# VectorE's small steps dealt out between the products and scans of a Mamba and mixture-of-experts layer

## The chip, the cores and the metric

The kernel runs on one core of a Trainium2 chip. The metric is the device time of one execution in microseconds. A core has TensorE (PE; its weight loads are shown as PEld), VectorE (DVE), ScalarE (ACT), GpSimd (POOL) and SyncE (SP), which here only issues transfers. Each engine works through its own list of instructions in order; semaphores tie the lists together.

## What is computed

Eight sequences of 512 tokens with 128 channels go through two blocks, each with a layer norm in front and a gated residual behind. Batch element i is "batch i" below.

```python
h = layernorm(x) * (1 + ca) + sa
x = x + ga * mamba(h)          # projections, softplus delta, scan, gate
h = layernorm(x) * (1 + cb) + sb
x = x + gb * moe(h)            # 8 experts and a shared one

def step(h, inp):              # inside mamba, over 512 tokens
    d_t, u_t, b_t, c_t = inp
    dA = exp(d_t[..., None] * A)
    h = h * dA + (d_t * u_t)[..., None] * b_t[:, None, :]
    return h, einsum('bdn,bn->bd', h, c_t)

router_probs = softmax(flat @ router_w + router_b)
topk_probs, topk_idx = top_k(router_probs, 2)
weights = zeros_like(router_probs).at[arange(T)[:, None], topk_idx].add(topk_probs)
```

The scan has 256 channels times 16 states. Everything is float32; the expert up-projection splits its factors into high and low parts and adds three products.

## The kernel before

The order of work is written out by hand, with no scheduler. Each engine's program calls `slots(b, a, n, m)` once for each slot i: **b** = batch i is scanned; **a** = batch i-1 goes through gate, output projection, router, experts; **n** = batch i+1 gets its convolution, projections and `delta`; **m** = batch i+2 gets its first layer norm. Two short slots come before slot 0, and a `tail` after slot 7 finishes batch 7. Slots 1 to 5 have all four roles, slot 0 has no a, slot 6 no m, slot 7 neither n nor m.

A scan is cut into 16 **units** of two states by 512 tokens. For a unit, VectorE makes the product `scan_input` (L1198, into the only PSUM buffer `IN`; reads `bc` and `du`, both in SBUF) and runs `scan` (L1207; reads `decay` in SBUF and `IN` in PSUM; writes one of four `state` buffers). ScalarE makes `decay` (L886). GpSimd's `readout` (L433) multiplies a state by C; it waits for the product of the next unit, so that it runs beside the next scan. TensorE's `y_add` (L516) adds the read-out state into PSUM; `scan` of unit u waits for `y_add` of unit u-4.

Between units, VectorE does the rest: for a, `gate_y` (L1217), `residual` (L1227) with the statistics of the second norm, `x1hat` (L1245), `split_h2` (L1311, the low part that the expert products wait for), `logits`, the ranking `top2`, and `finish` (L1316, which adds the residual for the output). For m, `stats` and `xhat` (L1159). For n, `make_delta` (L1171 to L1180) and `delta_x` (L1187). Steps in a row that use each other's result have a semaphore wait between them.

TensorE's list for a: `g_transpose` after `gate_y`, `out_proj`, filler transposes, `x1_transpose`, router, 18 `up` groups (L646 to L648, in three PSUM banks, so that the fourth waits for the first `gelu`), `y_add` of unit 3, `weights_transpose` (L655; waits for the ranking), then `down` (L678) and `mix_add` (L688) with `y_add` and, after `down` 4, `x_transpose` of m. ScalarE's list: 18 `gelu` (L1015), `weights_out` (L1008), `softplus_log` (L958, for which `make_delta` waits), then `mix_scaled` (L981) among decays; `skip_term` of n (L917) waits for `delta`. The next slot's `gate_y` waits for the last `y_add`.

## Time and profile before

| | |
|---|---|
| time, median of 3 runs | 691.35 us (687.95 to 692.08) |
| time of the profiled execution | 692.83 us |
| its span | 691.1 us |
| busy share PE / DVE / ACT / POOL | 87% / 87% / 70% / 46% |
| start of slots 1 to 7 (the `gate_y` of each) | 111.49, 188.29, 263.85, 339.39, 415.00, 490.55, 567.48 us |
| `gate_y` of the tail | 636.09 us |

The profile is of one execution. A row of the timeline gives start, duration, engine, line, what is written from what, and in brackets the idle time of the engine ahead of it with the instruction that ended it. Instructions of an engine overlap a little, so the cost of one is the distance between starts.

### The profile page before, as it was taken

The page shows a single profiled execution, that of the slowest core. Times are in us where ns is not written, and L with a number is a line of the kernel's source. Part 1 is how long each engine was busy: PE and PEld are TensorE (multiplying, and loading weights), DVE is VectorE, ACT ScalarE, POOL GpSimd, SP SyncE. Part 2 cuts the span into 40 slices and gives each one's busy share as a digit, 9 for nine tenths or more (in the row PEclk, how much of TensorE's full clock was granted, in tenths as well). Part 3 has the DMA queues.
Part 4 walks back from the last instruction along what each step waited for, and adds up shares of the span by engine and source line. Part 5 has one row for each costly group of instructions (what it writes and reads, how often), then busy time and mean ns, then how long its engine had stood idle before and what let it go on. Part 6 is the DMA issues. An engine that isn't in the chain of part 4 may idle for free.

```text
span 691.1 us, 9751 instructions
## 1 busy us (share of the span) xinstructions
PE 603.8 (87%) x3646; PEld 472.4 (68%) x3646; DVE 598.5 (87%) x713; ACT 486.4 (70%) x861; POOL 320.2 (46%) x171
## 2 busy tenths in 40 slices
PE   6776378999899999999999998999999957998897
PEld 4234344789466965788577956797578946698686
DVE  5399999999999999999999999999997999797416
ACT  3588643899579984999389966999389923973360
POOL 1026556445644556445553655446543664464000
PEclk9978579999999999999999999999999968999999
DMA  7324234314432235133431343223521442220000
GB/s 218 133 115 141 121 138 144 119 62 158 169 105 110 90 130 195 62 123 123 172 121 62 123 160 135 84 100 124 169 108 67 177 154 74 110 77 16 1 1 15
DMA packets 26704, 77.85 MB, mean 113 GB/s; under 512 B 3025, under 2 KB 17570, under 8 KB 18466
## 3 DMA queue, kind: packets, MB, share of 16 engines
q1 hardware_dynamic: 26178, 76.82, 31.0%
q8 instruction: 28, 0.46, 0.3%
q10 hardware_dynamic: 480, 0.43, 0.2%
q14 instruction: 18, 0.15, 0.1%
HBM read 74.61 MB, written 2.62 MB: 112 GB/s over the span
## 4 chain that ended last, share of the span: by engine, by line
PE 46%; DVE 25%; ACT 18%; issue 7%; POOL 2%; DMA 1%; DVEq 0%; POOLq 0%; ACTq 0%
DVE state L1207 12%; PE psum L516 7%; ACT decay L886 6%; DVE psum L1198 6%; PE psum L545 6%; PE psum L678 5%; ACT gT_mix L981 5%; PE psum L646 5%; PE psum L648 4%; PE psum L647 4%; PE psum L663 2%; PE psum L567 2%; POOL state L433 1%; ACT L867 1%; PE psum L594 1%
## 5 line engine op out<-in xcount | busy, mean ns | idle before, releaser
L433 POOL TENSOR_TENSOR state<-state,bc 128x1024 f32<-128x1024 f32 x127 | 300.1, 2363 | 298.1 <-DVE psum L1198 298.1
L1207 DVE TENSOR_TENSOR_SCAN state<-decay,psum 128x1024 f32<-128x1024 f32 x128 | 292.2, 2283 | 22.1 <-PE psum L516 9.6
L886 ACT ACTIVATE decay<-delta,a_neg 128x511 f32<-128x511 f32 x256 | 166.7, 733 | 10.4 <-DVE state L1207 10.3
L516 PE MATMUL psum<-ident,state 128*128 128x128 f32 x1024 | 141.7, 286 | 28.8 <-POOL state L433 28.8
L1198 DVE TENSOR_TENSOR psum<-bc,du 128x1024 f32<-128x1024 f32 x128 | 157.6, 1231 | 4.8 <-DVE state L1207 0.5
L516 PEld LDWEIGHTS psum<-ident,state 128*128 128x128 f32 x1024 | 122.9, 148 | 51.0 <-POOL state L433 38.8
L678 PE MATMUL psum<-down_w,h 128*128 128x128 f32 x896 | 109.9, 276 | 0.0
L678 PEld LDWEIGHTS psum<-down_w,h 128*128 128x128 f32 x896 | 104.4, 192 | 5.3 <-issue 5.3
L1015 ACT ACTIVATE h<-psum,vec 128x512 f32<-128x512 f32 x144 | 97.0, 689 | 2.9 <-PE psum L648 1.4
L981 ACT ACTIVATE gT_mix<-psum,w 128x128 f32<-128x128 f32 x224 | 65.3, 400 | 8.0 <-PE psum L688 6.4
L545 PE MATMUL psum<-h_sb,conv_in_wT 128*128 128x512 f32 x128 | 62.8, 639 | 9.2 <-ACT h_sb L896 9.2
L646 PE MATMUL psum<-h_hi,up_hi 128*128 128x512 f32 x144 | 59.3, 412 | 11.2 <-DVE h_lo L1311 5.8
L648 PE MATMUL psum<-h_hi,up_lo 128*128 128x512 f32 x144 | 57.7, 401 | 0.0
L647 PE MATMUL psum<-h_lo,up_hi 128*128 128x512 f32 x144 | 57.6, 400 | 0.0
L545 PEld LDWEIGHTS psum<-h_sb,conv_in_wT 128*128 128x128 f32 x128 | 25.4, 208 | 36.6 <-issue 27.1
L646 PEld LDWEIGHTS psum<-h_hi,up_hi 128*128 128x128 f32 x144 | 27.5, 191 | 20.8 <-ACT h L1015 8.5
L688 PE MATMUL psum<-ident,gT_mix 128*128 128x128 f32 x224 | 34.0, 274 | 2.9 <-ACT gT_mix L981 2.9
L965 ACT ACTIVATE g_soft<-psum 128x1024 f32<-128x1024 f32 x8 | 8.2, 1026 | 40.0 <-PE psum L587 40.0
L648 PEld LDWEIGHTS psum<-h_hi,up_lo 128*128 128x128 f32 x144 | 27.4, 191 | 6.7
L647 PEld LDWEIGHTS psum<-h_lo,up_hi 128*128 128x128 f32 x144 | 27.6, 191 | 6.0
L688 PEld LDWEIGHTS psum<-ident,gT_mix 128*128 128x128 f32 x224 | 26.0, 142 | 4.6 <-ACT gT_mix L981 4.6
L907 ACT ACTIVATE du<-psum,vec 128x512 f32<-128x512 f32 x16 | 10.8, 681 | 25.4 <-PE psum L545 23.3
(151 smaller groups left out, 664.1 us busy)
## 6 DMA issues: line engine op xcount, KB each, us to landing
...
```

What stands on the lines that cost most here:

```text
L433: pool.tensor_tensor(state[:, u % STATE_RING, :, :], state[:, u % STATE_RING, :, :], bc[:, pair % BC_RING, 1, first:first + NU, :], ALU.mu ...
L516: last = nc.tensor.matmul(Y[q][:, t * P:(t + 1) * P], state[:, u % STATE_RING, s, t * P:(t + 1) * P], ident[:, :], start=False, stop=(u in ...
L545: last = nc.tensor.matmul(A[q], conv_in_wT[:, q, k, :], h_sb[:, k:k + L], start=(k == 0), stop=(k == KC - 1))
L646: nc.tensor.matmul(bank, high, h2_hi[:, :], start=True, stop=False)
L647: nc.tensor.matmul(bank, high, h2_lo[:, :], start=False, stop=False)
L648: nc.tensor.matmul(bank, low, h2_hi[:, :], start=False, stop=True).then_inc(up_done, 1)
L678: last = nc.tensor.matmul(A[j % 2][:, e * DM:(e + 1) * DM], h1[:, (group * EG + e) * HQ + q, ts], down_w[:, group * EG + e, q, :], start=( ...
L886: last = nc.scalar.activation(decay[:, r, s, 1:L], delta[:, b.p, q, 1:L], ACT.Exp, scale=a_neg[:, q, k:k + 1])
L981: last = nc.scalar.activation(mix[:, j % 2, e, :], A[j % 2][:, e * DM:(e + 1) * DM], ACT.Copy, scale=w9[:, t, group * EG + e:group * EG + ...
L1015: nc.scalar.activation(h1[:, m, :], UP_RING[m % 3], ACT.Gelu, bias=vec[:, bias:bias + 1]).then_inc(gelu_done, 1)
L1198: nc.vector.tensor_tensor(IN, bc[:, pair % BC_RING, 0, first:first + NU, :], du[:, b.p, q:q + 1, :].broadcast_to([P, NU, L]), ALU.mult).th ...
L1207: nc.vector.tensor_tensor_scan(state[:, u % STATE_RING, :, :].rearrange("p n t -> p (n t)"), decay[:, u % DECAY_RING, :, :].rearrange("p n ...
```

## The change

VectorE's program for a slot is written anew as `scan_slots`. The steps for m and n that stood in blocks are cut up, and most stand singly between a product and its scan. Statistics of the first norm (`bn_x`) are taken one slot earlier, into a buffer of their own (`bn_in`), and `aggr_x`, `make_rstd` and `xhat` follow at the start of the next slot; in slot 0 both happen. `finish` moves to after the first scan of the next slot; SyncE's output store and residual load follow it there, and its load of x comes later. The ranking compares each probability with the others scaled by 1 or 1 - 2^-24 and so takes three passes over 256 numbers where it took five. TensorE does `y_add` of unit 3 after the third `up`, and `x_transpose` ahead of `down` 2.

```diff
+            def store(a):
+                sp.wait_ge(out_done, a.i + 1)
+                sp.dma_start(out[a.i].rearrange("(t p) d -> p t d", p=P),
+                             out_sb[:, :, :]).then_inc(out_stored, 16)
+
             def slots(b, a, n, m):
-                first_batch = n and isinstance(n.i, int) and n.i == 0
-                if m and first_batch:
+                if m and not b and n:
                     sp.wait_ge(xT_done, m.i)
                     load_x(m)
+                if a and a.i > 0:
+                    store(Batch(a.i - 1, 1 - a.p))
+                if a:
+                    load_residual(a)
...
-                if m and n and not first_batch:
-
-                    load_x(m)
                 if b:
                     load_bc(b, 2)
                     load_bc(b, 3)
-                if n:
-                    load_bc(n, 0)
+                if b and m and m.i + 1 < B:
+                    sp.wait_ge(xT_done, m.i + 1)
+                    load_x(Batch(m.i + 1, 1 - m.p))
                 if b and is_last(b):
                     sp.wait_ge(xT_done, B)
                     load_residual(b)
-                if a:
-                    sp.wait_ge(out_done, a.i + 1)
...
-                if b and not is_last(b):
-
-                    load_residual(b)
-                if n:
+                if n:
+                    load_bc(n, 0)
                     load_bc(n, 1)
...
+                if m and (a or not b):
+                    make_rstd(0, stats_done, rstd_eps, rstd_done, m)
                 for u in range(UN - 1):
                     if b:
                         readout(b, u)
+                    if m and b and not a and u == 1:
+                        make_rstd(0, stats_done, rstd_eps, rstd_done, m)
                     if a and u == 2:
                         make_rstd(1, stats2_done, rstd2_eps, rstd2_done, a)
-                    if m and u == 5:
-                        make_rstd(0, stats_done, rstd_eps, rstd_done, m)
...
-                    for k in range(M_UP):
+                for k in range(M_UP):
+                    if a:
                         up(a, n, k)
-                if b:
-                    y_add(b, 3)
+                    if b and k == 2:
+                        y_add(b, 3)
...
                 for u in range(8, UN - 2):
+                    if m and u == 8:
+                        x_transpose(m, n, a)
                     for j in MIX_AT[u]:
                         if a and j + 2 < DOWNS:
                             down(a, j + 2)
                         if a:
                             mix_add(a, j)
-                    if m and u == 10:
-                        x_transpose(m, n, a)
...
+            def bn_x(m, t):
+                if t == 0:
+                    dve.wait_ge(x_in, 16 * m.i + 16)
+                    if m.i > 0:
+                        dve.wait_ge(stats_done, m.i)
+                nc.vector.bn_stats(bn_in[:, t, :], x_sb[:, t, :]).then_inc(bn_done, 1)
...
+            def xhat(m, t):
+                dve.wait_ge(rstd_done, m.i + 1)
+                step = nc.vector.tensor_scalar(x_sb[:, t, :], x_sb[:, t, :],
+                                               mean_var[:, 0, t, 0:1], rstd[:, 0, t:t + 1],
+                                               ALU.subtract, ALU.mult)
+                if t == NT - 1:
+                    step.then_inc(xhat_done, 1)
...
+            def stats2(a):
+                x1_tile = residual_tile(a)
                 dve.wait_ge(x1_done, a.i + 1)
                 for t in range(NT):
                     last = nc.vector.bn_stats(bn[:, t, :], x1_tile[:, t, :])
                 last.then_inc(bn2_done, 1)
+                nc.vector.memset(pace, 0.0)
                 dve.wait_ge(bn2_done, a.i + 1)
-                nc.vector.memset(pace, 0.0)
                 for t in range(NT):
...
+            def tie_bars(a):
+                dve.wait_ge(prob_step, 6 * a.i + 3)
                 nc.vector.tensor_tensor(
-                    gt_eq[:, 1, :, :, :], gt_eq[:, 1, :, :, :],
-                    before[:, :, :].unsqueeze(1).broadcast_to([P, NT, E, E]),
+                    gt_eq[:, 1, :, :, :], pr[:, :, :].unsqueeze(3).broadcast_to([P, NT, E, E]),
+                    tie_scale[:, :, :].unsqueeze(1).broadcast_to([P, NT, E, E]),
                     ALU.mult).then_inc(prob_step, 1)
-                dve.wait_ge(prob_step, k + 6)
-                nc.vector.tensor_tensor(gt_eq[:, 0, :, :, :], gt_eq[:, 0, :, :, :],
-                                        gt_eq[:, 1, :, :, :], ALU.add).then_inc(prob_step, 1)
-                dve.wait_ge(prob_step, k + 7)
+
+            def beaten(a):
+                dve.wait_ge(prob_step, 6 * a.i + 4)
+                nc.vector.tensor_tensor(
+                    gt_eq[:, 0, :, :, :], pr[:, :, :].unsqueeze(2).broadcast_to([P, NT, E, E]),
+                    gt_eq[:, 1, :, :, :], ALU.is_gt).then_inc(prob_step, 1)
+
...
+                late = Batch(m.i + 1, 1 - m.p) if m and m.i + 1 < B else None
+                new = m if b.i == 0 else None
+                old = m if b.i > 0 else None
+
+                scan_input(b, 0)
+                if new:
+                    bn_x(new, 0)
+                    bn_x(new, 1)
+                if old:
+                    aggr_x(old)
+                scan(b, 0)
+                if a and a.i > 0:
+                    finish(Batch(a.i - 1, 1 - a.p))
+
+                scan_input(b, 1)
+                if new:
+                    bn_x(new, 2)
+                    bn_x(new, 3)
                 if a:
                     gate_y(a)
-                if b:
-                    scan(b, 1)
-                    scan_input(b, 2)
-                    scan(b, 2)
-                if b:
-                    scan_input(b, 3)
+                scan(b, 1)
+
+                scan_input(b, 2)
+                if new:
+                    aggr_x(new)
+                if old:
+                    xhat(old, 0)
+                scan(b, 2)
+
+                scan_input(b, 3)
                 if a:
                     residual(a)
-                if b:
-                    scan(b, 3)
+                if old:
+                    xhat(old, 1)
+                if a:
+                    stats2(a)
+                scan(b, 3)
                 if a:
                     x1hat(a)
-                if b:
-                    scan_input(b, 4)
-                    scan(b, 4)
+
+                scan_input(b, 4)
+                if new:
+                    xhat(new, 0)
+                    xhat(new, 1)
+                if old:
+                    xhat(old, 2)
+                scan(b, 4)
                 if a:
                     split_h2(a)
                     logits(a)
-                if b:
-                    scan_input(b, 5)
-                    scan(b, 5)
...
+
+                scan_input(b, 5)
+                if new:
+                    xhat(new, 2)
                 if m:
-                    stats(m)
-                if b:
-                    scan(b, 6)
-                if m:
-                    xhat(m)
...
+                scan(b, 5)
+                if a:
+                    prob_sum(a)
+                if n:
+                    relu_plus_exp(n)
+                if a:
+                    prob_inverse(a)
+
+                scan_input(b, 6)
+                if a:
+                    probs(a)
+                scan(b, 6)
+                if a:
+                    tie_bars(a)
+                    beaten(a)
+
+                scan_input(b, 7)
+                if a:
+                    ranks(a)
+                scan(b, 7)
+                if a:
+                    weights(a)
+
+                scan_input(b, 8)
+                if n:
+                    rounded_exp(n)
+                scan(b, 8)
+                if n:
+                    minus_rounded(n)
+
+                scan_input(b, 9)
+                if n:
+                    plus_log(n, 0)
+                scan(b, 9)
+
+                scan_input(b, 10)
+                if n:
+                    plus_log(n, 1)
+                scan(b, 10)
+
+                scan_input(b, 11)
+                scan(b, 11)
+
+                scan_input(b, 12)
+                if late:
+                    bn_x(late, 0)
+                scan(b, 12)
+
+                scan_input(b, 13)
+                if n:
+                    delta_x(n)
+                scan(b, 13)
+
+                scan_input(b, 14)
...
+                scan(b, 14)
+
+                scan_input(b, 15)
+                if late:
+                    bn_x(late, 3)
+                scan(b, 15)
```

VectorE in slot 2, from `residual` to `split_h2`. Before:

```order
L1198 TENSOR_TENSOR psum<-bc,du 128x1024
L1227 TENSOR_TENSOR x<-psum,x 128x512
L1231 BN_STATS bn<-x 128x6 x4
L1234 MEMSET router_stats 128x1
L1236 BN_AGGR mean_var<-bn 128x2 x4
L1207 SCALAR_TENSOR_TENSOR state<-decay,psum 128x1024
L1245 TENSOR_SCALAR out_sb<-x,mean_var,rstd 128x128 x4
L1198 TENSOR_TENSOR psum<-bc,du 128x1024
L1207 SCALAR_TENSOR_TENSOR state<-decay,psum 128x1024
L1311 TENSOR_TENSOR h_lo<-h,h_hi 128x512
```

After; L1214 is the product, L1223 the scan, L1169 one quarter of `xhat`, L1243 `residual`, L1264 `x1hat`, L1334 `split_h2`:

```order
L1214 TENSOR_TENSOR psum<-bc,du 128x1024
L1243 TENSOR_TENSOR x<-psum,x 128x512
L1169 TENSOR_SCALAR x_sb<-x_sb,mean_var,rstd 128x128
L1250 BN_STATS bn<-x 128x6 x4
L1252 MEMSET router_stats 128x1
L1255 BN_AGGR mean_var<-bn 128x2 x4
L1223 SCALAR_TENSOR_TENSOR state<-decay,psum 128x1024
L1264 TENSOR_SCALAR out_sb<-x,mean_var,rstd 128x128 x4
L1214 TENSOR_TENSOR psum<-bc,du 128x1024
L1169 TENSOR_SCALAR x_sb<-x_sb,mean_var,rstd 128x128
L1223 SCALAR_TENSOR_TENSOR state<-decay,psum 128x1024
L1334 TENSOR_TENSOR h_lo<-h,h_hi 128x512
```

One quarter of `xhat` now stands between `residual` and the statistics, and another behind the next product.

VectorE in slot 2, from unit 7 to unit 8. Before, L1171 to L1180 are `make_delta`, all behind one scan:

```order
L1198 TENSOR_TENSOR psum<-bc,du 128x1024
L1207 SCALAR_TENSOR_TENSOR state<-decay,psum 128x1024
L1171 TENSOR_TENSOR delta<-delta,g_soft 128x1024
L1174 TENSOR_SCALAR g_soft<-g_soft 128x1024
L1177 TENSOR_TENSOR delta<-delta,g_soft 128x1024
L1180 TENSOR_TENSOR delta<-delta,skip 128x512 x2
L1198 TENSOR_TENSOR psum<-bc,du 128x1024
L1207 SCALAR_TENSOR_TENSOR state<-decay,psum 128x1024
```

After; L1313 is `ranks`, L1318 `weights`, L1185 `rounded_exp`, L1191 `minus_rounded`, L1196 `plus_log`:

```order
L1214 TENSOR_TENSOR psum<-bc,du 128x1024
L1313 TENSOR_REDUCE gT_mix<-gT_mix 128x32
L1223 SCALAR_TENSOR_TENSOR state<-decay,psum 128x1024
L1318 SCALAR_TENSOR_TENSOR w<-gT_mix 128x4x8
L1214 TENSOR_TENSOR psum<-bc,du 128x1024
L1185 TENSOR_SCALAR g_soft<-g_soft 128x1024
L1223 SCALAR_TENSOR_TENSOR state<-decay,psum 128x1024
L1191 TENSOR_TENSOR delta<-delta,g_soft 128x1024
L1214 TENSOR_TENSOR psum<-bc,du 128x1024
L1196 TENSOR_TENSOR delta<-delta,skip 128x512
L1223 SCALAR_TENSOR_TENSOR state<-decay,psum 128x1024
L1214 TENSOR_TENSOR psum<-bc,du 128x1024
L1196 TENSOR_TENSOR delta<-delta,skip 128x512
```

`rounded_exp`, `minus_rounded` and the halves of `plus_log` now stand in three gaps, and `weights` two units later than before.

TensorE in slot 3, the end of the `up` groups. Before:

```order
L646 MATMUL psum<-h_hi,up_hi 128x512
L647 MATMUL psum<-h_lo,up_hi 128x512
L648 MATMUL psum<-h_hi,up_lo 128x512
L516 MATMUL psum<-ident,state 128x128 x8
L655 MATMUL psum<-ident,w 9x128 x4
L516 MATMUL psum<-ident,state 128x128 x8
L663 MATMUL psum<-h,down_w 128x512 x2
```

After, the place of `y_add` of unit 3, L524, behind the third group:

```order
L654 MATMUL psum<-h_hi,up_hi 128x512
L655 MATMUL psum<-h_lo,up_hi 128x512
L656 MATMUL psum<-h_hi,up_lo 128x512
L524 MATMUL psum<-ident,state 128x128 x8
L654 MATMUL psum<-h_hi,up_hi 128x512
L655 MATMUL psum<-h_lo,up_hi 128x512
L656 MATMUL psum<-h_hi,up_lo 128x512
```

It stood behind the eighteenth group and in front of `weights_transpose`.

## Rows read from the trace of the kernel before

**Rows 1.** The page: span, busy time and share of each engine.

```profile
span 691.1 us, 9751 instructions
PE 603.8 (87%) x3646; PEld 472.4 (68%) x3646; DVE 598.5 (87%) x713; ACT 486.4 (70%) x861; POOL 320.2 (46%) x171
```

**Rows 2.** VectorE's timeline, slot 3.

```profile
267.30 1.23 DVE L1198 TENSOR_TENSOR psum<-bc,du 128x1024 f32<-128x1024 f32 x1
268.67 2.29 DVE L1207 TENSOR_TENSOR_SCAN state<-decay,psum 128x1024 f32<-128x1024 f32 x1
270.99 1.23 DVE L1198 TENSOR_TENSOR psum<-bc,du 128x1024 f32<-128x1024 f32 x1
272.13 0.68 DVE L1227 TENSOR_TENSOR x<-psum,x 128x512 f32<-128x512 f32 x1
272.85 0.88 DVE L1231 BATCH_NORM_STATS2 bn<-x 128x6 f32<-128x128 f32 x4
...
274.06 2.25 DVE L1207 TENSOR_TENSOR_SCAN state<-decay,psum 128x1024 f32<-128x1024 f32 x1
276.23 1.09 DVE L1245 TENSOR_SCALAR out_sb<-x,mean_var,rstd 128x128 f32<-128x128 f32 x4
...
280.80 0.67 DVE L1311 TENSOR_TENSOR h_lo<-h,h_hi 128x512 fp32r<-128x512 f32 x1
...
296.18 2.29 DVE L1207 TENSOR_TENSOR_SCAN state<-decay,psum 128x1024 f32<-128x1024 f32 x1 [0.52 <-PE psum L516]
...
299.62 0.69 DVE L1174 TENSOR_SCALAR g_soft<-g_soft 128x1024 f32<-128x1024 f32 x1
...
302.82 1.23 DVE L1198 TENSOR_TENSOR psum<-bc,du 128x1024 f32<-128x1024 f32 x1
...
339.39 1.22 DVE L1217 TENSOR_TENSOR gT_mix<-psum,z_silu 128x1024 f32<-128x1024 f32 x1 [0.28 <-PE psum L516]
```

**Rows 3.** GpSimd's timeline, slot 3: the readouts behind products 2 and 3.

```profile
268.61 2.35 POOL L433 TENSOR_TENSOR state<-state,bc 128x1024 f32<-128x1024 f32 x1 [2.90 <-DVE psum L1198]
272.30 2.37 POOL L433 TENSOR_TENSOR state<-state,bc 128x1024 f32<-128x1024 f32 x1 [1.34 <-DVE psum L1198]
```

**Rows 4.** TensorE's timeline, slot 3: the fourth `up`, and what follows the last.

```profile
284.43 0.50 PE L646 MATMUL psum<-h_hi,up_hi 128*128 128x512 f32 x1 [0.53 <-ACT h L1015]
...
295.05 1.03 PE L516 MATMUL psum<-ident,state 128*128 128x128 f32 x8
```

**Rows 5.** ScalarE's timeline, slot 3: weights_out, softplus_log, mix_scaled 2.

```profile
296.56 0.58 ACT L1008 ACTIVATE rows<-psum 9x512 f32<-9x512 f32 x1 [0.62 <-PE psum L655]
...
298.46 1.06 ACT L958 ACTIVATE skip<-g_soft 128x1024 f32<-128x1024 f32 x1
...
308.13 1.14 ACT L981 ACTIVATE gT_mix<-psum,w 128x128 f32<-128x128 f32 x4 [0.25 <-PE psum L688]
```

**Rows 6.** VectorE's groups by line: busy us, mean ns, idle before.

```profile
L1159 DVE TENSOR_SCALAR x_sb<-x_sb,mean_var,rstd 128x128 f32<-128x128 f32 x32 | 9.0, 344 | 5.2 <-POOL rstd L423 5.2
...
L1174 DVE TENSOR_SCALAR g_soft<-g_soft 128x1024 f32<-128x1024 f32 x8 | 5.6, 694 | 1.4 <-ACT skip L958 1.1
...
L1284 DVE TENSOR_TENSOR gT_mix<-gT_mix,before 128x256 f32<-128x256 f32 x8 | 3.4, 425 | 0.3
...
L1104 DVE TENSOR_SCALAR h<-h 128x128 f32<-128x128 f32 x8 | 1.7, 282 | 0.0
...
L1393 DVE TENSOR_SCALAR gT_mix<-psum,w 128x128 f32<-128x128 f32 x4 | 1.4, 348 | 14.9 <-PE psum L800 14.9
```

**Rows 7.** VectorE's timeline, scan 7 of slots 6 and 7.

```profile
524.11 2.29 DVE L1207 TENSOR_TENSOR_SCAN state<-decay,psum 128x1024 f32<-128x1024 f32 x1 [3.38 <-PE psum L516]
...
601.15 2.29 DVE L1207 TENSOR_TENSOR_SCAN state<-decay,psum 128x1024 f32<-128x1024 f32 x1 [3.22 <-PE psum L516]
```

**Rows 8.** Stretches of tail and slot 7: each engine's busy us, PEclk, DMA.

```profile
652.90:656.20 3.30, 3.30 (x9) 2.56 (x8) 2.11 (x6) 2.05 (x5) 0.00 (x0) 0.50 0.00 0
577.00:582.00 5.00, 2.92 (x28) 2.68 (x26) 4.92 (x16) 0.00 (x0) 2.51 (x3) 1.00 0.49 193
```

129 lines of the change are left out of this document (64 added, 65 removed).

## The prediction

> **What bounds the kernel now.** I read the page first: TensorE and VectorE are both busy 87% of the span [rows 1], so neither share names the bound. The chain of waits does. In slots 1 to 5 it runs the same way each time, and `gate_y` comes every 75.5 to 75.6 us. From `gate_y` to `split_h2` it is VectorE alone: next to none of its gaps there is a wait. From `split_h2` (280.80 in slot 3) to the next `gate_y` (339.39) it is TensorE and ScalarE, 58.6 us [rows 2]: `up`, `weights_out`, then ScalarE nearly without a pause, then the convolution and the last `y_add`. VectorE works beside this and arrives a little early: it waits 0.52 us in scan 7 and 0.28 us at `gate_y` [rows 2]. So VectorE has under 2 us of slack a slot, and work taken from it behind `split_h2` is worth nothing in slots 1 to 5; work added ahead of `split_h2` costs in full. Slot 0, the back half of slot 6 and slot 7 are different: there the chain is VectorE's, and what it saves counts. In slots 6 and 7 it starts from scan 7, which waits 3.38 and 3.22 us for `y_add` of unit 3 [rows 7], stuck behind 18 `up` groups.
>
> **What a step in a gap costs.** Product to scan takes 1.37 us, product to a step that doesn't use it 1.14; scan to product 2.32, scan to a free step 2.17 [rows 2]. So a step put behind a product costs its own start-to-start length less 0.23 us, one behind a scan its length less 0.15. [...]
>
> **Slot 0**, VectorE's alone. Before, beyond the bare units: statistics 1.21 - 0.23 = 1.0 (as 272.85 to 274.06), `xhat` with its wait 1.2, `make_delta` 302.82 - 296.18 - 2.32 = 4.3, `delta_x` 1.0; 7.5 us. After: three pairs of `bn_x` at 2 x 0.22 - 0.23, 0.6 in all, single ones free; two pairs of `xhat` quarters (a quarter is 0.25, the spacing inside the group of four at 276.23) 0.5; `relu_plus_exp` and `minus_rounded` 1.0 each; `rounded_exp` and two `plus_log`, 0.6 each less 0.23, 1.1; `delta_x` 0.9; 5.1 to 5.2 us. Gain 2.3, less 0.6 for the collisions below: **-1.7 us**.
>
> **Slots 1 to 5, TensorE and ScalarE.** TensorE idles for the first `gelu` ahead of the fourth `up` (0.53 us, and the first matmul then takes longer) [rows 4]. `y_add` of unit 3, some 0.87 us, now fills this; its readout is long done. TensorE reaches `weights_transpose` about 0.9 us earlier. The weights now come two units later: counted from `split_h2` with the gap costs (units 5, 6 and 7, `relu_plus_exp` and the ranking between them) VectorE writes them after 14.3 to 14.5 us, and TensorE gets there after 14.3; a wait of 0 to 0.3 us. `weights_out`, which waited 0.62 us for TensorE [rows 5], can gain that and is then held by the last `gelu`. But `x_transpose` (0.44 us) now stands ahead of `down` 2, and `mix_scaled` 2 already waited 0.25 us for it [rows 5]. It gains 0.2 to 0.5 us; behind it ScalarE has no pause. I take 0.3 a slot: **-1.5 us**. Two passes fewer in the ranking (0.42 us each, the row with `before` [rows 6]) only make the weights less late.
>
> **The delta.** VectorE reaches `rounded_exp` some 15.6 us after `split_h2`, but `softplus_log` ends 299.52 - 280.80 = 18.7 after it [rows 5], about 18.3 now. So nearly 3 us of what VectorE saves in slots 1 to 6 turns into this wait, in which nothing but scan 8 is queued. Scan 8 still starts at about 18.9 instead of 23.4 (302.82 + 1.36 [rows 2]), and the dealt steps behind it take back 1.3 to 1.5. `skip_term` on ScalarE needs `delta` at 29.6; it is there at 28.3 to 28.6. The first `bn_x` and the loads of x and the residual have 5 us and more of room in SyncE's list: the store waits for `finish`, 2.9 us later than the slot's start, and nothing behind it is due in that time.
>
> **Slots 1 to 5, VectorE ahead of `split_h2`.** New here are `aggr_x` and `finish`, ahead of `gate_y`, hidden in its slack of now 2 to 3 us, and three quarters of `xhat`. Two follow a product: 0.02 us each. The one behind `residual` costs 0.25 less the 0.12 of the wait it fills: 0.1. Together 0.16 a slot: **+0.8 us**. Next, who reads what. The readout behind product 3 runs from 272.30 to 274.67 [rows 3]. The quarter behind `residual` would start at about 272.73, inside it. No row shows such a step inside a readout; the bounds are: it runs beside it, nothing more to pay, or it waits for its end, 1.9 us. [...] And products never run inside a readout: one ended at 268.61 + 2.35 = 270.96 and product 3 began at 270.99 [rows 2, 3]; the kernel starts readouts behind a product for that. `xhat` is nearest to the product, and I take the high end: 5 x 1.9 = **+9.5 us**. [...]
>
> **Collisions at the edges.** A quarter behind product 2 or 4 starts 0.17 us ahead of the readout and pushes it back, so that the next product or `split_h2`, which came just as the readout ended, waits 0.1: 0.2 a slot, between 0 and 0.4: **+1.0 us**. The like of `plus_log` and `delta_x` cost 0.15 each, counted in slots 0 and 6.
>
> **Slot 6.** Scan 8 is bound by `softplus_log` and starts 4.5 us earlier than now; 1.3 us of dealt steps and 0.45 of collisions come off, and `finish` leaves the slot (-0.4, counted). Product 0 of batch 7, its readout, the last `y_add` and `gate_y` follow: **-2.9 us**. **Slot 7.** Scan 7 waits no more, but scan 9 needs `y_add` of unit 5, which TensorE does only 0.96 us earlier: scan 9 gains 1.8 of the 3.2 us. `finish` moves behind the last scan; the end gains **-2.0 us**. The tail is TensorE's; its ranking ends 14 us before it is needed: 0.
>
> **Sum.** -1.7 - 1.5 + 0.8 + 9.5 + 1.0 - 2.9 - 2.0 = +3.2 us. The profiled execution would go from 692.83 to 696.0; it lies 1.5 us above the median, and from 691.35 the forecast is **694.6 us**. A change below 1% (6.9 us) is about what a measurement of this kernel can't tell from none.
>
> **Rivals.** (1) The quarters run beside the readouts. Then 9.5 and all collisions (1.0 + 0.6 + 0.45) go: -8.4 us, **683.0**. [...] (2) **Slower by the clock.** The wait behind `residual` also makes TensorE pause some 2 us more ahead of `x1_transpose`. [...] Against: slot 7 had a like pause of 2.1 us and kept 1.00 [rows 8]. (3) The readout comes first also at products 2 and 4, and these quarters wait 2.4 us too: 10 more waits, +24, **718**. Against: they are issued 0.17 us ahead. (4) The change doesn't do what it says: the weights or `delta` come 0.5 to 1 us later than I count and TensorE stands; 2.5 to 5 us on top of the forecast.
>
> **Chances.** Forecast 0.48, (1) 0.27, (2) 0.11, (3) 0.05, (4) 0.09. Predicted time: the forecast's. The range takes in (1) and (2), with 1 us of give below (1) for the TensorE gain (0.2 to 0.5 a slot): 682 to 703; (3) and the outer parts of the rest lie outside, under 2 in 10. Faster by over 1% (under 684.4) is about 0.7 of (1): 0.19, with a little of the forecast 0.20. Slower by over 1% (above 698.3): (2), (3), a third of (4) and a tenth of the forecast, 0.24. Within 1%: 0.56.
>
> **What would show it.** In the timeline of slots 1 to 5: the quarter of `xhat` behind `residual` starts, or ends, with the readout, not 0.6 us after `residual`'s start, and `gate_y` to `split_h2` grows from 17 to about 19 us. In slots 1 to 6 `rounded_exp` waits for `softplus_log` some 2.5 us. Scan 7 waits for TensorE nowhere. From `split_h2` to the next `gate_y` 58.3 us instead of 58.6. `gate_y` of slot 1 at 109.8, the stretch of slot 6 shorter by 2.9 and of slot 7 by 2.0 us. [...]

## The result, and the profile after

| | before | after |
|---|---|---|
| device time, median | 690.05 us (687.95 to 692.08, 4 runs) | 711.3 us (710.03 to 715.54, 4 runs) |
| span of the profiled execution | 691.1 us | 710.1 us |

The ratio is 1.0317, with a 95% interval of 1.0277 to 1.0358: the change makes the kernel 3.2% slower. Forecast were 694.6 us and a range of 682 to 703; the time lies outside it.

The head of the page of the changed kernel, to be read beside [rows 1]:

```profile
span 710.1 us, 9742 instructions
PE 609.2 (86%) x3646; PEld 478.3 (67%) x3646; DVE 592.4 (83%) x691; ACT 487.4 (69%) x861; POOL 333.6 (47%) x171
```

VectorE's share falls, and the kernel takes longer all the same. The table has the stretches from one `gate_y` to the next, with four kernels that are told below beside them: the kernel before with only `y_add` moved, and the changed kernel with one cost or another mended.

| slot | before | after | y_add alone | quarter moved | block kept, ScalarE mended | all mended |
|---|---|---|---|---|---|---|
| 1 | 76.80 | 79.44 | 75.03 | 76.32 | 78.54 | 74.99 |
| 2 | 75.56 | 81.76 | 75.02 | 81.79 | 81.40 | 74.98 |
| 3 | 75.54 | 78.35 | 75.00 | 77.17 | 78.40 | 74.99 |
| 4 | 75.61 | 81.31 | 75.06 | 76.32 | 78.46 | 75.02 |
| 5 | 75.55 | 79.72 | 75.03 | 77.17 | 78.40 | 74.97 |
| 6 | 76.93 | 75.59 | 75.40 | 74.80 | 74.89 | 74.87 |
| 7 | 68.61 | 68.44 | 67.83 | 67.85 | 67.99 | 68.01 |

Slots 1 to 5 hold 21.5 of the 19.0 us between the spans. Up to `gate_y` of slot 1 it is +0.6, slots 6 and 7 give 1.3 and 0.2 back, and the tail 1.6 (there the clock fell 17 to 20 us behind `gate_y` before, and not after). Five things stand in the trace of after.

**The block.** VectorE and GpSimd in slot 3, behind product 3, to be read beside [rows 2, 3] (start, length, engine, line; L1243 is `residual`, L1169 the quarter of `xhat`, L1264 `x1hat`, L1334 `split_h2`, L439 the readout):

```profile
281.58 0.68 DVE L1243 TENSOR_TENSOR x<-psum,x 128x512 f32<-128x512 f32 x1
282.18 2.01 DVE L1169 TENSOR_SCALAR x_sb<-x_sb,mean_var,rstd 128x128 f32<-128x128 f32 x1
284.11 0.86 DVE L1250 BATCH_NORM_STATS2 bn<-x 128x6 f32<-128x128 f32 x4
...
289.61 0.34 DVE L1169 TENSOR_SCALAR x_sb<-x_sb,mean_var,rstd 128x128 f32<-128x128 f32 x1
289.87 2.28 DVE L1223 TENSOR_TENSOR_SCAN state<-decay,psum 128x1024 f32<-128x1024 f32 x1
292.06 0.67 DVE L1334 TENSOR_TENSOR h_lo<-h,h_hi 128x512 fp32r<-128x512 f32 x1
```

```profile
281.75 2.36 POOL L439 TENSOR_TENSOR state<-state,bc 128x1024 f32<-128x1024 f32 x1 [1.34 <-DVE psum L1214]
```

The same step with the same shape takes 0.34 us behind product 4 and 2.01 us behind `residual`, where it ends as the readout does (281.75 + 2.36 = 284.11). It shows as busy time, not as a wait. So it goes in slots 1, 3, 4 and 5; `gate_y` to `split_h2` takes 18.79 us there instead of 16.95.

**The pairs of slot 0.** Two quarters stand behind one product there, twice. The first starts 0.16 us ahead of the readout (55.05 against 55.21), and the second is then shut out; the two together take 2.63 instead of some 0.6 us:

```profile
55.05 2.63 DVE L1169 TENSOR_SCALAR x_sb<-x_sb,mean_var,rstd 128x128 f32<-128x128 f32 x2
...
61.05 2.65 DVE L1169 TENSOR_SCALAR x_sb<-x_sb,mean_var,rstd 128x128 f32<-128x128 f32 x2
```

**The transfer of slot 2.** SyncE's list around the end of slot 1, and `residual` in slot 2:

```profile
188.43 0.43 SPq L389 DMA_DIRECT2D gate_row<-gateT  x1
197.51 0.32 SPq L391 DMA_DIRECT2D gate_row_sb<-gate_row  x1
197.88 0.43 SPq L357 DMA_DIRECT2D out_dram<-out_sb  x1
198.35 0.51 SPq L352 DMA_DIRECT2D x<-_attn_hidden_states_dram  x1
```

```profile
204.45 0.69 DVE L1243 TENSOR_TENSOR x<-psum,x 128x512 f32<-128x512 f32 x1 [4.54 <-DMA x<-_attn_hidden_states_dram]
```

The gate row goes out to DRAM and has to land before it is read back; that is 9.1 us of waiting in the list, with the residual's load of slot 2 now behind it. `residual` waits 4.54 us.

**ScalarE's two new waits,** slot 3, to be read beside [rows 5] (L990 is `mix_scaled` 2, L926 `skip_term`), and VectorE's at the same time:

```profile
319.75 1.14 ACT L990 ACTIVATE gT_mix<-psum,w 128x128 f32<-128x128 f32 x4 [0.69 <-PE psum L696]
320.76 1.35 ACT L895 ACTIVATE decay<-delta,a_neg 128x511 f32<-128x511 f32 x2
322.61 1.33 ACT L926 ACTIVATE skip<-du,vec 128x512 f32<-128x512 f32 x2 [0.50 <-DVE delta L1196]
```

```profile
310.80 0.69 DVE L1185 TENSOR_SCALAR g_soft<-g_soft 128x1024 f32<-128x1024 f32 x1 [2.75 <-ACT skip L967]
313.37 2.29 DVE L1223 TENSOR_TENSOR_SCAN state<-decay,psum 128x1024 f32<-128x1024 f32 x1 [1.88 <-ACT decay L895]
```

`mix_scaled` 2 waited 0.25 us before and waits 0.69 now, by the 0.44 of `x_transpose`. `skip_term` waits for `delta`. VectorE gets to `rounded_exp` early, as forecast, and then meets a second wait that the forecast didn't have: scan 8 needs decay 8, and ScalarE makes that only behind `softplus_log` and a table load of 1.28 us. Both waits of VectorE and both of ScalarE stand in every slot 1 to 5 (that of `rounded_exp` is 2.75 to 4.55 us).

**The clock.** Two stretches from 12 to 24 us behind `gate_y` in slots 3 and 4 of after (columns: stretch, its length, busy time and instructions of PE, PEld, DVE, ACT and POOL, granted clock, DMA share, GB/s), then the one of slot 3 in the kernel with all costs mended:

```profile
285.00:297.00 12.00, 10.05 (x60) 9.02 (x60) 11.48 (x19) 9.34 (x15) 5.50 (x4) 0.86 0.25 104
364.00:376.00 12.00, 10.06 (x53) 9.02 (x52) 11.34 (x17) 9.13 (x15) 5.79 (x4) 0.72 0.23 89
```

```profile
273.00:285.00 12.00, 10.89 (x70) 9.27 (x69) 11.67 (x17) 11.71 (x19) 4.84 (x3) 1.00 0.27 96
```

The granted clock was 0.50 for part of this stretch in each of slots 1 to 5 of after; in slot 3 from 16.0 to 19.4 us behind `gate_y`, where TensorE's 128x128 matmuls come every 0.21 instead of 0.11 us. TensorE waited 1.94 us just ahead (4.90 us in slot 2, behind the late residual):

```profile
288.62 0.66 PE L625 MATMUL psum<-ident,out_sb 128*128 128x128 f32 x4 [1.94 <-DVE out_sb L1264]
```

### The profile page after: what moved, and what is told of

Same layout as the page of the kernel before. It is cut to its first block, busy times and chain, and to the rows that moved or that the text cites. A ratio compares the mean times of both kernels' runs of the same rounds, so it can differ in the third digit from the quotient of the medians.

```text
span 710.1 us, 9742 instructions
## 1 busy us (share of the span) xinstructions
PE 609.2 (86%) x3646; PEld 478.3 (67%) x3646; DVE 592.4 (83%) x691; ACT 487.4 (69%) x861; POOL 333.6 (47%) x171
## 4 chain that ended last, share of the span: by engine, by line
DVE 36%; ACT 26%; PE 24%; issue 7%; DMA 5%; POOL 1%; SPq 0%; DVEq 0%; POOLq 0%; ACTq 0%
DVE state L1223 20%; ACT h L1024 10%; DVE psum L1214 8%; ACT decay L895 5%; PE psum L553 5%; PE psum L524 4%; ACT gT_mix L990 3%; DMA x_sb<-_attn_hidden_states_dram 2%; PE psum L654 2%; PE psum L656 1%; PE psum L655 1%; POOL state L439 1%; PE psum L575 1%; DMA gate_row<-gateT 1%; ACT L895 1%
## 5 line engine op out<-in xcount | busy, mean ns | idle before, releaser
L439 POOL TENSOR_TENSOR state<-state,bc 128x1024 f32<-128x1024 f32 x127 | 311.6, 2454 | 295.7 <-DVE psum L1214 293.2
L1223 DVE TENSOR_TENSOR_SCAN state<-decay,psum 128x1024 f32<-128x1024 f32 x128 | 291.8, 2280 | 22.0 <-ACT decay L895 16.9
L524 PE MATMUL psum<-ident,state 128*128 128x128 f32 x1024 | 143.7, 288 | 32.3 <-POOL state L439 32.3
L1214 DVE TENSOR_TENSOR psum<-bc,du 128x1024 f32<-128x1024 f32 x128 | 158.0, 1234 | 4.3
L524 PEld LDWEIGHTS psum<-ident,state 128*128 128x128 f32 x1024 | 124.1, 149 | 55.0 <-POOL state L439 37.6
L990 ACT ACTIVATE gT_mix<-psum,w 128x128 f32<-128x128 f32 x224 | 64.6, 388 | 10.2 <-PE psum L696 8.6
L620 PE MATMUL psum<-ident 128*128 128x128 f32 x210 | 28.7, 288 | 0.0
```

Source lines behind the costliest of these rows:

```text
L439: pool.tensor_tensor(state[:, u % STATE_RING, :, :], state[:, u % STATE_RING, :, :], bc[:, pair % BC_RING, 1, first:first + NU, :], ALU.mu ...
L524: last = nc.tensor.matmul(Y[q][:, t * P:(t + 1) * P], state[:, u % STATE_RING, s, t * P:(t + 1) * P], ident[:, :], start=False, stop=(u in ...
L990: last = nc.scalar.activation(mix[:, j % 2, e, :], A[j % 2][:, e * DM:(e + 1) * DM], ACT.Copy, scale=w9[:, t, group * EG + e:group * EG + ...
L1214: nc.vector.tensor_tensor(IN, bc[:, pair % BC_RING, 0, first:first + NU, :], du[:, b.p, q:q + 1, :].broadcast_to([P, NU, L]), ALU.mult).th ...
L1223: nc.vector.tensor_tensor_scan(state[:, u % STATE_RING, :, :].rearrange("p n t -> p (n t)"), decay[:, u % DECAY_RING, :, :].rearrange("p n ...
```

## The experiments

Each edit is against the changed kernel unless it says otherwise; "before" in a line of numbers is the kernel before in runs beside it.

**1. The quarter behind x1hat.**

```diff
                 if a:
                     residual(a)
-                if old:
-                    xhat(old, 1)
                 if a:
                     stats2(a)
                 scan(b, 3)
                 if a:
                     x1hat(a)
+                if old:
+                    xhat(old, 1)
```

> The changed kernel with one move: the quarter of xhat that stood behind `residual` now stands behind scan 3, after x1hat, where no readout of the kernel's queue is in its middle. Theory (the quarter is blocked for the rest of a readout, and TensorE's longer pause behind it also costs clock): in slots 1, 3, 4 and 5 the quarter takes 0.3 instead of 2.0 us, gate_y to split_h2 is back to some 17.2 us, TensorE's pause ahead of x1_transpose back to about 0.2 us, and the granted clock of the `up` stretch goes back to 1.00. 4 x 1.7 for the block and 1 to 1.5 a slot for the clock: 10 to 13 us less, 698 to 701. Slot 2 keeps its wait for the residual's transfer. If only the block counts and the clock is a mere bystander: 7 us less, 704. If the block is not the cause (the quarters cost by their mere work): under 1 us, 710 to 711.

703.26 us (before 688.2), ratio 1.0215 (1.0183 to 1.0247); 8 us better. All quarters take 0.34 us, `gate_y` to `split_h2` 17.25 us, and TensorE waits 0.14 us at most ahead of `x1_transpose` in slots 1, 3, 4 and 5. These four slots are 3.0 us shorter each on average, 1.5 ahead of `split_h2` and 1.4 behind it. The time lies between what the theory gave with the clock and without it: in slots 1 and 4 the clock stays up (76.32 us), in 3 and 5 a dip (a stretch at 0.50) comes at another place, ahead of `x1_transpose`, 8.6 to 12.1 us behind `gate_y` (77.17 us). The rows are of slot 3, with the dip, and of slot 4:

```profile
277.00:285.00 8.00, 8.00 (x26) 4.68 (x25) 7.90 (x15) 3.59 (x6) 5.65 (x4) 0.80 0.31 109
354.00:362.00 8.00, 8.00 (x37) 4.71 (x37) 7.90 (x15) 4.45 (x8) 5.48 (x4) 1.00 0.28 94
```

**2. The same quarter, walked with a stride.** In `xhat`, for t = 1:

```diff
+                quarter = x_sb[:, t, :].rearrange("p (c k) -> p k c", k=2)
-                step = nc.vector.tensor_scalar(x_sb[:, t, :], x_sb[:, t, :],
+                step = nc.vector.tensor_scalar(quarter, quarter,
```

> The changed kernel with the quarter of xhat behind `residual` left in its place, but its 128 numbers a partition walked in the order 0, 2, 4, ... 126, 1, 3, ... 127, for both operand and result. The work and the result are the same. [...] Rival (any VectorE step with both ends in SBUF, or with two pointers, is blocked by a running readout): the quarter again ends with the readout after 2.0 us, and the time is that of the changed kernel, 711.

712.2 us, ratio 1.035 (1.0322 to 1.0377). The strided quarter takes 2.01 us and ends with the readout. But it takes 0.34 us in slot 2, where the late residual puts it outside a readout, as long as without the stride. So the stride didn't slow the step, and the run doesn't say whether a slower step would run inside the readout. It only says that a stride is no cure, as its time is the rival's 711.

**3. What is blocked.** Experiment 1 with a step that does nothing useful at the quarter's old place, another kind in each slot (`o` is 128 numbers a partition of `gT_mix`):

```diff
+                if i == 0:
+                    nc.vector.tensor_scalar(o, down_w[:, 0, 0, :], 2.0, 1.0, ALU.mult, ALU.add)
+                elif i == 1:
+                    nc.vector.bn_stats(gT_mix[:, 0:6], down_w[:, 0, 0, :])
+                elif i == 2:
+                    nc.vector.tensor_tensor(o, down_w[:, 0, 0, :], down_w[:, 0, 1, :], ALU.add)
+                elif i == 3:
+                    nc.vector.tensor_copy(o, down_w[:, 0, 0, :])
+                elif i == 4:
+                    nc.vector.tensor_scalar(o, down_w[:, 0, 0, :], 2.0, None, ALU.mult)
+                elif i == 5:
+                    nc.vector.tensor_reduce(gT_mix[:, 0:1], down_w[:, 0, 0, :], AX.X, ALU.add)
```

> Which steps does a running readout block? The kernel with the quarter moved behind x1hat, and in its old place behind `residual`, some 0.4 us into the readout, another step of 128 numbers a partition whose result nobody uses, a different kind in each slot: slot 1 tensor_scalar with two constants, slot 2 bn_stats (one operand, result of 6 numbers), slot 3 tensor_tensor with two SBUF operands, slot 4 tensor_copy, slot 5 tensor_scalar with one constant, slot 6 tensor_reduce (one operand, one number). [...] Rival (only steps with pointer scalars, as xhat, are blocked): slots 1 to 6 all short, slot 3 perhaps not. Rival (any step that starts behind the readout's start is blocked): all six about 2 us, which the statistics in the same stretch speak against.

One run, 711.82 us. The six steps, and the readout beside the last of them:

```profile
121.48 2.01 DVE L1253 TENSOR_SCALAR gT_mix<-down_w 128x128 f32<-128x128 f32 x1
205.22 0.28 DVE L1255 BATCH_NORM_STATS2 gT_mix<-down_w 128x6 f32<-128x128 f32 x1
285.61 2.07 DVE L1257 TENSOR_TENSOR gT_mix<-down_w 128x128 f32<-128x128 f32 x1
365.36 2.00 DVE L1259 COPY gT_mix<-down_w 128x128 f32<-128x128 f32 x1
443.50 2.01 DVE L1261 TENSOR_SCALAR gT_mix<-down_w 128x128 f32<-128x128 f32 x1
521.82 0.28 DVE L1263 TENSOR_REDUCE gT_mix<-down_w 128x1 f32<-128x128 f32 x1
```

```profile
521.39 2.36 POOL L439 TENSOR_TENSOR state<-state,bc 128x1024 f32<-128x1024 f32 x1 [1.34 <-DVE psum L1214]
```

Both rivals are out, by one execution: copy, tensor_scalar with constants and tensor_tensor on two SBUF operands (2.00 to 2.07 us) wait for the readout's end (they end within 0.15 us of it in slots 1, 3, 4 and 5), and tensor_reduce (0.28 us) runs inside it. The bn_stats of slot 2 fell outside any readout and proves nothing; the statistics of [rows 2] inside the readout of [rows 3] do.

**4. and 5. Is it the pause that lowers the clock?** The pause ahead of `x1_transpose` filled with small matmuls, and then with long ones:

```diff
-                    keep_busy(a, n, 14)
+                    keep_busy(a, n, 30 if b else 14)
```

```diff
+                if count == 14 and n:
+                    pe.wait_ge(up_split, 1)
+                    for k in range(8):
+                        nc.tensor.matmul(A[1], up_hi[:, 0, 0:P],
+                                         up_hi[:, 0:2, :].rearrange("p e h -> p (e h)"), ...)
```

> The changed kernel with 30 instead of 14 filler matmuls ahead of x1_transpose in slots 1 to 7 (16 x 0.117 = 1.9 us more), so that TensorE is busy through the pause that the blocked quarter makes. The block stays. Theory (the pause lowers the granted clock of the matmuls behind it): the pause falls under 0.3 us in slots 1, 3, 4 and 5, the granted clock between x1_transpose and the last `up` is 0.95 or more there, and 1 to 1.5 us a slot come back: 4 to 7 us less, 704 to 707; slot 2 keeps a pause of some 3 us. Rival (the clock falls for another reason, or the `up` stretch isn't limited by it): within 1 us of 711. The fillers could also come too late and cost up to 1 us a slot in slots 6 and 7: 712.

> The changed kernel with 8 more matmuls of 128x512 (the shape and type of the `up` products, 0.23 us each, 1.9 us together) behind the 14 fillers of 128x128, ahead of x1_transpose, in slots 1 to 6. The block behind `residual` stays. With 16 more small fillers the pause was gone and the clock still fell in slots 1, 2 and 4. Theory (it is long matmuls that are missing there, not a busy engine): with these the granted clock stays 1.00 from x1_transpose to the last `up` in slots 1, 3, 4 and 5, and 3 to 6 us come back: 705 to 708. Rival (the fall has nothing to do with what TensorE does in this pause): dips as before, 711 to 714.

714.89 us (before 688.2), ratio 1.039 (1.0363 to 1.0417), and 713.43 us (before 691.15), 1.0328 (1.0278 to 1.0377): no gain from either. In 4 the wait is 0.19 us in slots 1, 4 and 5, and the clock falls all the same in 1 and 4, and not in 5 (rows of slots 4 and 5). In 5 it is 0.10 us at most in slots 1, 3, 4 and 5; the clock falls 20 us behind `gate_y` in slots 1 and 3, and 8 to 12 us behind it in 2, 4 and 5.

```profile
367.00:379.00 12.00, 10.78 (x70) 9.39 (x69) 11.93 (x19) 9.52 (x15) 5.97 (x4) 0.86 0.28 104
446.00:458.00 12.00, 10.78 (x80) 9.47 (x79) 11.90 (x22) 9.87 (x17) 5.85 (x4) 1.00 0.33 117
```

So an empty place filled with work that nobody needs didn't buy the clock back.

**6. The gate row at the end of slot 7.**

```diff
-                if b and b.i == 1:
+                if b and is_last(b):
                     sp.wait_ge(gate_steps, 4)
```

> The changed kernel with SyncE's small transfer of the gate row (out to DRAM, a wait, and back) moved from the end of its list of slot 1 to the end of its list of slot 7. Theory (its 9 us hold the store and the residual's load of slot 2): in slot 2 `residual` no longer waits 4.5 us. The quarter of xhat behind it then falls into the readout like in the other slots and costs 1.7 to 2.0 us, so the slot gains 2.5 to 3 us and its share of clock, 3 to 4 in all: 707 to 708. Rival (the residual's own transfer is slow there, beside the bc transfers): no change, 711.

711.27 us, ratio 1.0331 (1.0299 to 1.0363). The mechanism holds, the time doesn't: `residual` doesn't wait in slot 2, its quarter is blocked for 2.01 us like the others, and the slot takes 79.63 instead of 81.76 us. But the clock falls in that slot as in after, the profiled span is only 1.8 us shorter, and the median doesn't show it: it is the rival's 711, not the forecast's 707 to 708.

**7. The kernel before with y_add moved, alone.**

```diff
-                    for k in range(M_UP):
+                for k in range(M_UP):
+                    if a:
                         up(a, n, k)
-                if b:
-                    y_add(b, 3)
+                    if b and k == 2:
+                        y_add(b, 3)
```

> The kernel before with one part of the change alone: y_add of unit 3 stands between up 2 and up 3 and not behind the last up. The forecast gave this part 0.3 us in each of slots 1 to 5 and most of the 2 us of slot 7: 687 to 688. What the trace of the changed kernel says since (shared_down waits for weights_out, and that waits for the last gelu, so TensorE's head start is lost again): nothing in slots 1 to 5; scan 7 waits no more in slots 6 and 7, which is worth 1 to 3 us together: 686 to 689 against 688 to 690 of the kernel before. If y_add at that place pushes a gelu, 0.3 to 0.9 us a slot worse: 690 to 693.

685.3 us (before 691.15), ratio 0.9924 (0.9894 to 0.9954): faster by 0.8%. Slots 2 to 5 take 75.0 instead of 75.6 us, so the 0.5 us of TensorE's wait [rows 4] is a gain in full, and between 110 and 550 us the clock doesn't fall. The revised expectation (nothing in slots 1 to 5) was wrong.

**8. The ranking in three passes, on top of 7.** The whole of `top2` stays behind scan 5:

```diff
-                nc.vector.tensor_tensor(gt_eq[:, 1, :, :, :], other, mine, ALU.is_equal
-                                        ).then_inc(prob_step, 1)
...
+                nc.vector.tensor_tensor(
+                    gt_eq[:, 1, :, :, :], pr[:, :, :].unsqueeze(3).broadcast_to([P, NT, E, E]),
+                    tie_scale[:, :, :].unsqueeze(1).broadcast_to([P, NT, E, E]),
+                    ALU.mult).then_inc(prob_step, 1)
```

> The kernel before with y_add of unit 3 moved, and with the ranking in three passes in place of five, in one piece behind scan 5; nothing dealt out. Theory: VectorE's 0.8 us are slack in slots 1 to 5, since weights_out is held by the last gelu (0), and shorten slots 6 and 7 by up to 0.8 us each where VectorE is late: 0 to 1.6 us under y_add alone, 683 to 686. Rival: nothing at all.

684.07 us (before 688.51), ratio 0.9927 (0.99 to 0.9955), no difference from 7 that can be measured. Slots 1 to 5 are 0.03 to 0.07 us shorter, slots 6 and 7 0.24 and 0.08.

**9. x_transpose at unit 8, on top of 7.**

```diff
+                    if m and u == 8:
+                        x_transpose(m, n, a)
                     for j in MIX_AT[u]:
...
-                    if m and u == 10:
-                        x_transpose(m, n, a)
```

> The kernel before with y_add of unit 3 moved (684 to 686 us) and with x_transpose moved from unit 10 to unit 8, as the change has it; nothing else. Theory: x_transpose ahead of down 2 delays mix_scaled 2 by 0.44 us, ScalarE ends its slot 0.4 us later while TensorE doesn't, so the wait ahead of the last mix_add grows from 0.52 to about 0.95; 75.45 us a slot, 2 us in all, 687 to 688. If that longer idle time at the slot's end is what brings the clock down (all slots of all kernels with 1.3 us of idle time there kept their clock, but for two; of those with 2.1 most lost it), dips appear some 7 us behind gate_y in two or more of the slots, 0.85 us each, up to 4 us more. Rival (x_transpose's place is harmless): 684 to 686.

687.65 us (before 688.51), ratio 0.9961 (0.9939 to 0.9984). Slots 1, 3, 4 and 5 take 75.44 to 75.52 us: 0.42 to 0.46 more each, as forecast; slot 2 has a dip of the clock (76.62), 8.9 us behind `gate_y` (the expectations count such places some 2 us too early). Against the kernel before, the two moves together gain 0.1 us in slots 3 to 5.

**10. First attempt at a mended kernel.** The gate row as in 6, `x_transpose` at unit 10, the quarters gone from their places behind products 2 to 5, and:

```diff
-                    if n and n.i > 0 and j == 3:
+                    if n and n.i > 0 and j == 4:
                         skip_term(n)
...
                 scan(b, 5)
+                if m:
+                    xhat(m, 0)
+                    xhat(m, 1)
...
                 scan(b, 6)
+                if m:
+                    xhat(m, 2)
+                    xhat(m, 3)
```

> The changed kernel with all that was found mended: two quarters of xhat behind scan 5 and two behind scan 6, so none behind a product and none ahead of split_h2; x_transpose again at unit 10; skip_term one block of mix_scaled later; the gate row's transfer at the end of SyncE's list of slot 7. Theory: gate_y to split_h2 is 16.95 us in slots 1 to 5, the waits of mix_scaled 2 (0.70), of skip_term (0.44 to 0.50) and of the residual in slot 2 are gone, split_h2 to the next gate_y is 58.0 to 58.6, and a slot takes 75.0 to 75.6 us where the clock stays up; slots 6 and 7 keep their 2 to 3 us; the time is 684 to 689, 0 to 1% under the kernel before. Rival (something in the dealt-out order beyond these five costs too, the waits of rounded_exp and scan 8 for instance): slots stay at 76.3 us or more, 692 to 697.

696.33 us (before 691.15), ratio 1.0078 (1.0051 to 1.0105): the rival's time, for reasons of its own. The quarters ahead of the ranking hold the weights back (first row, `weights_out`), and `skip_term` at its new place lets `mix_scaled` 3 come too early (second row). Beside that the clock falls in slots 1 and 2 (65 us behind `gate_y`) and in 4 (8.7 us), with no block in the kernel:

```profile
300.57 0.58 ACT L1017 ACTIVATE rows<-psum 9x512 f32<-9x512 f32 x1 [0.68 <-PE psum L663]
...
315.24 1.14 ACT L990 ACTIVATE gT_mix<-psum,w 128x128 f32<-128x128 f32 x4 [0.74 <-PE psum L696]
```

**11. and 12. Two steps behind one product again.** In both, `x_transpose` stands at unit 10, and:

```diff
                 if n:
                     plus_log(n, 0)
+                    plus_log(n, 1)
                 scan(b, 9)
```

In 11 the four quarters stand behind scan 7 and the weights, and the gate row as in 6; in 12 they and the gate row stay where the change put them.

> The changed kernel with its four costs mended, in other places than in the run before: all four quarters of xhat behind scan 7 and the weights, where VectorE otherwise waits for softplus_log; x_transpose again at unit 10; both plus_log steps behind product 9, so that skip_term at its old place finds delta; the gate row's transfer at the end of slot 7. Theory (these four are all that the change costs): 16.95 us from gate_y to split_h2, 58.1 from there to the next gate_y as in the kernel with y_add alone, a granted clock of 1.00 in slots 1 to 5, so 75.0 a slot, and slots 6 and 7 under 75.4 and 67.8: 683 to 686, the same as y_add alone or up to 2 us better. Rival (the dealt-out steps hold weights or delta back): weights_out or skip_term waits 0.4 us or more, a slot takes 75.5 to 76.5 and dips of the clock come back: 689 to 695.

> The changed kernel with ScalarE's two losses mended (x_transpose again at unit 10, both plus_log steps behind product 9), but with the quarter of xhat still behind `residual`, blocked for 2 us, and with the wait for the residual in slot 2. Which of two pauses lowers the clock? Theory A (the longer idle time at the slot's end does): the pause of 1.9 us ahead of x1_transpose stays, the clock keeps 1.00 in slots 1, 3, 4 and 5, and these take 18.8 + 58.1 = 76.9 us: 694 to 697 in all. Theory B (the pause ahead of x1_transpose does): dips 14 to 21 us behind gate_y stay, 0.5 to 1.6 us each: 698 to 702. If the two mended losses were nothing: 709 to 711.

699.37 us (before 688.51), ratio 1.0121 (1.0088 to 1.0155), and 715.4 us, 1.0355 (1.031 to 1.04). Both miss, by the pair (slot 4 of 11):

```profile
384.19 1.23 DVE L1214 TENSOR_TENSOR psum<-bc,du 128x1024 f32<-128x1024 f32 x1
385.32 3.45 DVE L1196 TENSOR_TENSOR delta<-delta,skip 128x512 f32<-128x512 f32 x2
```

3.45 us for two steps of 0.69; the readout beside them runs from 385.55 to 388.23. With it VectorE is the bound: in slot 4 of 11 it gets to `gate_y` 59.67 us behind `split_h2`, and waits for nothing there. In 11 the clock also falls in slots 2, 3 and 5, 8.0 to 12.2 us behind `gate_y`, with no block; in 12 it doesn't fall behind the block in any slot, only behind the late residual in slot 2.

**13. and 14. The same without the pair.**

```diff
                 scan_input(b, 9)
                 if n:
                     plus_log(n, 0)
                 scan(b, 9)
-                scan_input(b, 10)
                 if n:
                     plus_log(n, 1)
+                scan_input(b, 10)
```

> The changed kernel with ScalarE's two losses mended, this time without a second step in a gap: x_transpose at unit 10, plus_log of the second half behind scan 9, where the readout is all but over (in the run before, two plus_log behind one product took 3.45 us, the second being blocked, and made VectorE the bound up to gate_y). The quarter behind `residual` stays blocked. Theory: plus_log 0.7 to 0.9 us each, skip_term doesn't wait, 18.8 + 58.1 to 58.4 = 77.0 us in slots 1, 3, 4 and 5 where the clock stays up, 81 in slot 2; 700 to 703 in all. On the clock: if the longer idle time at the slot's end was what brought it down, it stays 1.00 in slots 3 to 5 in spite of the pause of 1.9 us ahead of x1_transpose; if the pause does it, dips 14 to 21 us behind gate_y come back, 0.5 to 1.6 us each: 703 to 708.

> The kernel with all four costs mended, with the second plus_log behind scan 9 in place of beside the first one. Theory (the pair of plus_log was the only cost left): gate_y to split_h2 16.95, from there 58.1, clock 1.00 in slots 1 to 5: 75.0 us a slot, 683 to 686. Rival (VectorE is late also without the pair, because scan 8 waits for decay 8 behind softplus_log and all the dealt-out steps stand behind it): VectorE reaches gate_y 58.5 us or more behind split_h2, 75.5 to 76.5 a slot, 687 to 693.

13 (the block stays): 706.24 us (before 689.37), ratio 1.024 (1.02 to 1.0281). 14 (all mended): 684.31 us, ratio 0.9918 (0.9886 to 0.9951). 14 is 27.0 us better than the change, and the same as `y_add` alone. In 13 the clock falls in all of slots 1 to 5 (0.72, 0.72, 0.86, 0.87, 0.86 in the same stretch), in 14 in none of them. The rows are of slots 3 and 4 of 13:

```profile
284.00:296.00 12.00, 9.03 (x55) 7.66 (x53) 11.93 (x18) 9.39 (x15) 5.96 (x4) 0.86 0.24 89
362.00:374.00 12.00, 9.03 (x54) 7.65 (x54) 11.91 (x21) 9.79 (x15) 5.96 (x4) 0.87 0.26 106
```

**15. Fillers at the slot's end.** Where TensorE waits 1.37 us for the last `mix_scaled`:

```diff
+                            if b and j == DOWNS - 1:
+                                for k in range(7):
+                                    nc.tensor.transpose(A[0][:, 0:P], ident[:, :], ident[:, :])
                             mix_add(a, j)
```

> The changed kernel with 7 filler matmuls (0.8 us together) ahead of the last mix_add of slots 1 to 7, where TensorE waits 1.37 us for ScalarE, 0.52 us in the kernel before. Nothing else: the block and its pause stay. Theory A (the longer idle time at the slot's end brings the clock down a little later): the idle time there goes from 2.1 to 1.3 us a slot, the dips of slots 1 to 6 vanish or at least half of them do, and 4 to 9 us come back: 702 to 707. Theory B (the pause of 1.9 us ahead of x1_transpose does it, or short filler matmuls don't count): dips as before, 710 to 712.

708.35 us (before 689.37), ratio 1.0275 (1.0227 to 1.0322). The wait is down to 0.61 us. The clock falls in slots 1 to 4 as in after, from 16 to 20 us behind `gate_y` on, and at 8 us in slot 5. The time lies between the two forecasts, but the dips that theory A (the idle time at the slot's end does it) wanted gone are there: it isn't borne out.

## Why the prediction was wrong

**The bound: right.** `gate_y` to `split_h2` is VectorE's and costs in full, the rest is TensorE's and ScalarE's. Every kernel here reads so, until a pair of steps makes VectorE late behind `split_h2` too (11, 12).

**The block: right in kind and price.** The high end (1.9 us behind `residual`) was taken, and 2.01 against 0.34 us and 18.79 against 16.95 were measured, in 4 slots instead of 5, since the residual came late in slot 2. These 7.4 us hold the other quarters and their collisions too, so they stand against 9.5 + 0.8 + 1.0. Rival (1) is out, and so is (3): behind products 2 and 4 a quarter takes 0.34 us. That the quarter would be held up like a product, for 1.9 us in each of five slots, was the author's estimate, and no row of the kernel before shows it; in after it took 2.01 us, in four slots. What decides that a step is held up is not shown, by 2 either; 3 shows which of five kinds were.

**The step that failed first: the block's effect on TensorE's clock, which the sum put at nothing.** This was rival (2), held to be 0.11 likely on the strength of slot 7, which had a like pause and kept its clock [rows 8]. One slot's quiet was no evidence: in after the same slot has a pause of 2.14 us, and the clock falls 18.5 us behind its `gate_y`, later than the stretch of [rows 8] reaches (14.5 us). The one move of 1 prices the block at 3.0 us a slot, half of it behind `split_h2`. In 13, which keeps the quarters where the change put them, `split_h2` to `gate_y` takes 59.60 to 59.75 us in slots 1, 3, 4 and 5, and in 14 58.03 to 58.08: the lower clock costs 1.6 us a slot there (half of the 3.30 us at a granted clock of 0.50 in [rows 8], 1.65, would have said so), and the slots are 3.4 to 3.5 us longer, not 1.9. In after the like stretch is 0.5 to 3.4 us longer than the 59.07 of a slot without a dip. With 1.65 us more in each of five slots the forecast would have been 702.8, still 8.5 us too low, by the steps that follow.

**The second: "TensorE and ScalarE, -1.5 us".** 0.3 us a slot was taken for `y_add` net of `x_transpose`. `y_add` alone gives 0.5 (7) and `x_transpose` costs 0.44 (9), which leaves 0.1. And `skip_term`'s wait for `delta` costs 0.50, where the text had it in time by 1 us; the 1.88 us that scan 8 waits for decay 8 were not in the sum that gave this time. Together, in the slots of 1 with no dip, `split_h2` to `gate_y` is 59.07 against 58.05 in 14: 1.0 us a slot, and 0.45 more than before instead of 0.3 less.

**The third: "5 us and more of room in SyncE's list".** The list was followed for the store and not for the gate row's 9.1 us, which stood behind the residual's load in the order before and stands ahead of it now: 21.75 us from `gate_y` to `split_h2` in slot 2 against 16.95, 4.8 us.

Slots 1 to 5 add up. After takes 400.6 us there, and 14 takes 375.0. The difference of 25.6 is 4 x 1.85 = 7.4 for the block, 4.8 for slot 2, and 13.4 behind `split_h2`: 5 x 1.0 for ScalarE's waits, which leaves 8.4 for the clock.

**The fourth: slot 0, -1.7 us.** From the first scan to `gate_y` of slot 1 before takes 70.2 us, after 72.3 and 14 68.6; the first scan itself starts 1.5 us earlier in after, so that only 0.6 of the 2.1 us show at `gate_y`. The working of the dealing out was right (14, with the quarters behind scan 7: -1.6), but the pairs were priced at 0.5 together and cost 2.35 each: product 5 to scan 5 takes 3.72 us (59.91 to 63.63) where 1.37 is usual, and 13's slot 0, with the same pairs, takes 72.4. The text had seen that a quarter starts ahead of the readout and stopped there; the second of the pair doesn't.

**Slots 6 and 7: too much gained.** Forecast -2.9 and -2.0, measured -1.3 and -0.2, in 14 -2.1 and -0.6, and with `y_add` alone (7) -1.5 and -0.8, more than the whole change gave. Scan 8 was to start behind `softplus_log`, and starts 1.88 us later, behind decay 8; in slot 7 it waits 5.62 us for it.

**What stays open.** Why the clock falls. Three places have to be kept apart. 15 to 25 us behind `gate_y` it goes with the block. In slots 1 to 5 of all the runs TensorE waited 1.93 us or more for a blocked step 23 times, and the clock fell there in 21; the two others are slots 3 and 4 of 12. In the 39 slots with neither block nor late residual (before, 1, 7, 8, 9, 10, 11, 14) it never did. But 8 to 12 us behind `gate_y` it falls in 8 of these 39 too, and in two at 65 us. And filling the pause (4, 5) left the fall in four slots where TensorE waited under 0.2 us. So the pause ahead of `x1_transpose` is a companion of the fall and not shown to be its cause.
